# Down's low-rank inputs on the two column halves of the TensorE array, and one output-projection weight piece outside the weight ring

**Trace summary.** How to read it: one execution, slowest core, us unless ns; L and a number is a source line. 1 busy time by engine, 2 the same in 40 slices (tenths; PEclk the granted TensorE clock), 3 DMA queues, 4 the chain that set the end, 5 groups by cost and what they waited for, 6 DMA issues and landing times.

```text
span 3916.2 us, 42260 instructions; the slowest of 8 cores (3870.5 to 3916.2 us)
## 1 busy us (share of the span) xinstructions
PE 3843.2 (98%) x17770; PEld 1699.9 (43%) x17770; DVE 1009.9 (26%) x1184; ACT 671.9 (17%) x643; POOL 306.5 (8%) x574
## 2 busy tenths in 40 slices
PE   7999999999999999999999999999999999999999
PEld 3444444444444444444444444444444444444444
DVE  2522345333222421122211122211212112122114
ACT  1335553455410321000000000000000000000001
POOL 1000000000000000000000000001000010000000
PEclk8889999999999999999999999999999999999999
DMA  7464445545565544446344645347353455634444
GB/s 111 65 109 74 75 72 78 81 76 79 108 137 81 114 73 80 78 74 123 69 76 81 127 76 112 72 76 140 64 122 66 82 107 98 123 67 76 78 84 125
DMA packets 94416, 353.16 MB, mean 90 GB/s; under 512 B 10510, under 2 KB 14862, under 8 KB 88342
## 3 DMA queue, kind: packets, MB, share of 16 engines
q0 software_dynamic: 84064, 293.38, 45.2%
q1 hardware_dynamic: 10166, 57.07, 4.6%
HBM read 631.02 MB, written 12.73 MB: 164 GB/s over the span
## 4 chain that ended last, share of the span: by engine, by line
PE 94%; DVE 2%; ACT 2%; issue 1%; DMA 1%; DVEq 0%; POOL 0%; ACTq 0%; POOLq 0%
PE PS L620 67%; PE PS L855 18%; PE PS L683 3%; PE PS L640 2%; PE PS L896 1%; PE PS L810 1%; PE PS L839 1%; ACT GU L1020 1%; DVE ACC L1101 1%; PE PS L823 1%; DMA HOMEL<-wstream 1%; PE PS L709 0%; DVE XB L1230 0%; ACT L1003 0%; DVE GU L1191 0%
## 5 line engine op out<-in xcount | busy, mean ns | idle before, releaser
L620 PE MATMUL PS<-XA,RINGF 128*128 128x512 bf16 x4224 | 921.9, 379 | 6.4 <-ACT GU L1020 6.4
L620 PE MATMUL PS<-U,RINGA 128*128 128x512 bf16 x3200 | 711.4, 387 | 0.0
L620 PE MATMUL PS<-XB,RINGF 128*128 128x512 bf16 x2944 | 642.8, 379 | 6.5 <-ACT GU L1020 6.5
L620 PEld LDWEIGHTS PS<-XA,RINGF 128*128 128x128 bf16 x4224 | 408.9, 98 | 510.3 <-issue 24.9
L620 PEld LDWEIGHTS PS<-U,RINGA 128*128 128x128 bf16 x3200 | 317.9, 99 | 393.3 <-issue 67.5
L620 PEld LDWEIGHTS PS<-XB,RINGF 128*128 128x128 bf16 x2944 | 284.6, 98 | 362.6 <-issue 24.9
L855 PE MATMUL PS<-RINGF,GU 128*128 128x512 bf16 x1672 | 365.9, 380 | 16.4 <-DVE XB L1230 9.3
L620 PE MATMUL PS<-XA,RINGA 128*128 128x512 bf16 x1664 | 377.6, 392 | 0.0
L511 POOL DMA_DIRECT2D RINGF<-wstream x352 | 188.0, 537 | 2363.4 <-PE PS L896 1191.6
L1101 DVE TENSOR_TENSOR ACC<-ACC,PS 128x1024 f32<-128x1024 f32 (+1 forms) x104 | 118.2, 1136 | 709.4 <-PE PS L823 494.5
L1020 ACT ACTIVATE GU<-PS 128x1024 bf16<-128x1024 f32 x44 | 45.1, 1025 | 1386.7 <-PE PS L896 1386.7
(11 more groups left out here) (146 smaller groups left out, 1999.8 us busy)
## 6 DMA issues: line engine op xcount, KB each, us to landing
RINGF<-wstream POOLq DMA_DIRECT2D x304, 512.0 KB, 6.4
RINGA<-wstream POOLq DMA_DIRECT2D x96, 640.0 KB, 7.1
RINGA<-wstream POOLq DMA_DIRECT2D x52, 512.0 KB, 6.2
XB<-x1t SPq DMA_DIRECT2D x16, 1024.0 KB, 15.1
RINGF<-wstream POOLq DMA_DIRECT2D x40, 384.0 KB, 4.6
XA<-x1t SPq DMA_DIRECT2D x12, 1024.0 KB, 15.2
ACC<-xn SPq DMA_DIRECT2D x8, 1024.0 KB, 31.2
out<-ACC SPq DMA_DIRECT2D x8, 1024.0 KB, 3.8
```

The source lines that it names most:

```text
L620: mm = e.matmul(PS[s][:, n0:n0 + HALF], buf[:, o + k * 128:o + k * 128 + 128], rhs(k)[:, n0:n0 + HALF], start=(k == 0), stop=(k == kb - 1 ...
```

**Timings so far.**

| What | Value |
|---|---|
| Median of three runs | 3881.72 us |
| The profiled execution's own time, its span (core 2) | 3917.71 us, 3916.2 us |
| Spans of the cores in it | 3870.5 to 3916.2 us |
| TensorE busy | 3843.2 us, 98% |
| VectorE, ScalarE, GpSimd busy | 1009.9, 671.9, 306.5 us |
| Chain that ended last: TensorE, VectorE, ScalarE | 94%, 2%, 2% |
| Line 810 (`dqa`), share of that chain | 1% |
| HBM read | 631.02 MB |

**Computes.**

```python
out = einsum('bsh,ho->bso', left * right, Wo) + bo            # output projection, 2560 -> 2048
x = layernorm(x + out)
def _fused_linear(x, W, qa, qb, scale, w):
    out = x @ W.T
    a = einsum('th,krh->tkr', x, qa)                          # rank inputs: 8 * 8 = 64 rows per expert
    b = einsum('tkr,khr->tkh', a, qb)
    return out + scale * einsum('tkh,tk->th', b, w)
def expert(...):                                              # 8 of them, and a shared one without rank part
    xe = x + w @ muW.T
    gate = silu(_fused_linear(xe, gW, gqa, gqb, gs, w))
    up = _fused_linear(xe, uW, uqa, uqb, us, w)
    return _fused_linear(gate * up, dW, dqa, dqb, ds, w)      # "down", 1408 -> 2048
```

**Patch.** The `dqa` weights lose their zero padding: each expert's piece is 128x64 per k block and not 128x128. The two experts' matmuls of one k block and one half of the tokens stand one behind the other, expert 0 into PSUM partitions 0 to 63 and expert 1 into 64 to 127. The loop therefore goes over k outside and over the experts inside, and each step waits for the product of the second expert. The number of matmuls stays 44 for each pair of experts.

The last weight piece of the output projection, `("wo", 3, 3)`, gets a space of its own, HOMEW, where the GL buffers lay, and it is loaded ahead of chunk 1's pieces, once the last left-times-right product is done.

```diff
             def dqa(ins, f=f, h=h):
-                a = np.zeros((KB_I, 128, 128), np.float32)
-                a[:, :, h * 64:h * 64 + 64] = gf(ins, "L0_ffn_down_qa", f).reshape(64, II).T.reshape(
-                    KB_I, 128, 64)
-                return a.transpose(1, 0, 2).reshape(128, KB_I * 128)
-            P.append((("dqa", p, h), 128, KB_I * 128, dqa))
+                a = gf(ins, "L0_ffn_down_qa", f).reshape(64, II).T.reshape(KB_I, 128, 64)
+                return a.transpose(1, 0, 2).reshape(128, KB_I * 64)
+            P.append((("dqa", p, h), 128, KB_I * 64, dqa))
...
+        HOME_W = at("HOMEW", 2560, BF16, O_XB + 24576)
...
+                elif key == ("wo", NC_ - 1, 3):
+                    where[key] = (HOME_W, 0, None)
+                    landed[key] = (homew_in, 16)
...
             for c in range(NC_):
-                for i in range(4):
-                    load(("wo", c, i), ("wo", c, i) if i < 3 else
-                         ("wo", c, 3) if c < NC_ - 1 else ("wo3", NT - 1))
+                if c == 1:
+
+                    e.wait_ge(lr_ready, KB_H)
+                    load(("wo", NC_ - 1, 3))
+                for i in range(4 if c < NC_ - 1 else 3):
+                    load(("wo", c, i), ("wo", c, i) if i < 3 else ("wo", c, 3))
...
                     for h in (0, 1):
                         wait_piece(e, ("dqa", p, h))
-                        buf, o, _ = where["dqa", p, h]
-                        for k in range(KB_I):
-                            e.wait_ge(gu_ready, gu_nth(2 * p + h, k))
-                            for n0 in (0, HALF):
-                                mm = e.matmul(PS[s][:, n0:n0 + HALF], buf[:, o + k * 128:o + k * 128 + 128],
+                    for k in range(KB_I):
+                        e.wait_ge(gu_ready, gu_nth(2 * p + 1, k))
+                        for n0 in (0, HALF):
+
+                            for h in (0, 1):
+                                buf, o, _ = where["dqa", p, h]
+                                mm = e.matmul(PS[s][h * 64:h * 64 + 64, n0:n0 + HALF],
+                                              buf[:, o + k * 64:o + k * 64 + 64],
                                               gu_(2 * p + h, k)[:, n0:n0 + HALF],
-                                              start=(h == 0 and k == 0), stop=(h == 1 and k == KB_I - 1))
+                                              start=(k == 0), stop=(k == KB_I - 1))
                     mm.then_inc(ready[s], 1)
```

More of the change, by code:

```diff
@@ L343, in build_kernel @@
         homex_in = [sem("homex_in%d" % i) for i in range(4)]
+        homew_in = sem("homew_in")
         x0_in = [sem("x0_in%d" % i) for i in range(8)]
```

**Predicted.** TensorE, busy 98% of the span and 94% of the chain, was taken to bound the kernel. Terms: 18 - 1 + 6.5 = 23.5 us, and 3881.7 - 23.5 = 3858 us, range 3850 to 3867 us.

**Outcome.** Run time went down by 0.58%.

The changed kernel takes 0.9942 of the time before, with a 95% interval of 0.9922 to 0.9961. Before is 3882.05 us (median of four runs), so that is 22.5 us less, between 15.1 and 30.3. The changed kernel's runs took 3858.52 to 3860.6 us.

A forecast was written before the change was run, and what follows sets the result against it.

The forecast's parts named there:

- The step that sized the pairs: Down's rank inputs: 22 side-by-side steps of 0.219 us plus 0.1, so 9.6 falls to about 5.0 us per pair.
- the four matmuls on row halves: Existing row-half pairs in the kernel: four such matmuls take 0.54 us where four single ones would take 0.88.
- 0.1 us for entering and leaving: Row-half pairs: the 0.1 us above two full steps, taken as the cost of entering and leaving.
- The step that kept this on the path: Around the rank inputs: last product ends 2163.8, wanted about 2165.0; next addition about 2168.4, input lands 2167.2; saving stays.
- The 1 us taken off for an input that lands late: Next input's first addition: only about 1 us of margin, so 1 us off for cores where it is late.
- The step on the projection's last weight piece: Output projection: loaded early, the piece saves the 5.35 us wait and about 2 us of slow matmuls; 6.5 counted.
- half a us for the LayerNorm's smaller slack: Projection: 6.5 of 7 us counted because the first tile's LayerNorm then has less slack.
- 18: Rank inputs of down: 4.6 us less per pair of experts, four times, 18 us in all.

**Why the prediction was right, with one term too large and one left out.**

Forecast was 3858 us (3850 to 3867), 23.5 us less than before; measured were 22.5 us less (15.1 to 30.3), with runs of 3858.5 to 3860.6 us. Faster was given 0.89.

**The main cause is that two matmuls run at once.** With the two experts' rank inputs on the two column halves of the array, one behind the other in the program, their 44 matmuls take 4.89 us per pair of experts where they took 9.62, four times, 18.9 us. With everything else of the change in place but the halves not next to each other they took 8.79 us and the kernel 3874.25 and 3875.25 us. With the halves alone and the weight piece as before it took 3865.0 to 3868.5 us, with the piece alone 3875.9 to 3877.7.

**The step that sized the pairs** was near: 5.0 us was forecast and 4.89 measured. It took the four matmuls on row halves, 0.54 us, and read from them 0.1 us for entering and leaving. That reading was wrong. 22 steps of 0.216 us are 4.75, 0.14 less than measured, but the 44 full-width matmuls before also took 0.12 more than their steps (9.62 against 9.50), and 64 full-width ones take 13.92 where the steps are 13.82. So 0.1 us belongs to each such group in the chain, whatever its shape, and the halves add some 0.02 to it. The Trainium skill, TensorEngine Tiling (Array Packing), "Theoretical Speedup", gives up to twice the speed for a dimension of 64 or less. This trace agrees: 9.62 / 4.89 = 1.97. "Key Properties" of the same page of the Trainium skill says that changing the mode drains the engine. In this trace the first step takes 0.24 us (0.23 before) and the others 0.216, so little of it is seen.

**The step that kept this on the path** held: the last product did not make the matmuls wait, and the next input's addition still begins 2.8 us after them. The 1 us taken off for an input that lands late was not needed: where the clock did not fall, the time from one pair's rank inputs to the next pair's was 520.5 to 520.7 us with the halves and 525.3 before, so 4.6 to 4.8 us were kept each time. In its place something that the prediction did not have took 2.6 us. Shortly behind the rank inputs TensorE waits 2 us for VectorE, in both kernels, and behind that wait the granted clock was at times 0.83 over 10 us and not 1.00, 1.7 us lost each time. That happened 2.75 times per core in the kernel after and 1.25 times before. With the halves alone it was 2.5 times, and the spans averaged over the cores fell by 16.9 us and not by 18.9.

**The step on the projection's last weight piece was mis-sized:** 6.5 us were counted, 4.3 came on average (4.7 on core 0; 5.4 by the medians of the kernel with this part alone). The prediction read a wait of 5.35 us and the half clock behind it as both gone, with half a us for the LayerNorm's smaller slack. That wait was of one core, and the cores had 3.1 to 5.4 us, 4.4 on average. And the first tile's LayerNorm takes longer (1251.97 to 1258.31 us, 6.3 us) than the matmuls of the next tile (4.3 us). The old DMA wait and the slow matmuls behind it had covered that. Now it shows as a wait of 2.3 us, and on five of eight cores the clock falls behind it again. With ScalarE's table load of 1.28 us moved out of that chain the wait was 0.99 us and the clock fell on none of the eight cores.

Terms as measured: 18.9 - 2.6 + 4.3 = 20.6 us, inside the interval; the spans averaged over the cores fell by 21.9 us, and no run shows where the last 1.3 us come from. That the total was only 1 us off is in part luck: 18 was 0.9 low and the 1 us taken off was not needed, the projection was 2.2 high, and the 2.6 us of the clock were left out.

**What stays open:** why the clock falls behind one pair's wait and not behind another's. The kernels with narrow matmuls had the drop 22, 20 and 20 times of 24 (20 also with the halves apart, in 8.79 us), the two with padded weights 10 and 8 times. But with the weight piece alone all eight cores had it behind the first pair and none behind the second and third, with the same matmuls ahead of it. So the kind of matmul alone does not decide. The time from pair to pair differs between these kernels too, and no run varied it by itself or filled the wait to see whether the drop goes.

**What to carry to other kernels.**

Two matmuls whose outputs have 64 rows each can go on the two column halves, next to each other in the program. Padding them with zeros to 128 took twice the array time here, and the order of the loops is what brought the gain (1.97 times as fast as neighbours, 1.09 apart). When a wait is removed, follow the chain that ran in its shadow (here the first LayerNorm with its table load) and take off only what remains, and look whether the clock falls behind the new wait as it did behind the old. Where the engine is 98% busy, read short waits for what follows them too: here 2.3 us of waiting cost 4.0 on five of eight cores.

**What the runs showed of the hardware that was not expected.**

- Matmuls on one column half overtook those on the other. With 22 on one half followed by 22 on the other, the second half's first three started at 2122.44, 2122.68 and 2122.89 us, the first half's last three at 2122.65, 2122.86 and 2123.08; the fourth ran beside the very last of the first half, and these four pairs together brought 9.62 down to 8.79 us. The Trainium skill, TensorE: Matmul & The Clock Gate, "The mechanism", has matmuls in strict order of the program in start and end. This trace differs for column halves in the starts, and the total agrees: four steps of 0.216 us fewer are 0.86 us, and 0.83 were saved.
- The granted clock fell to half speed for some matmuls behind a wait of 2.0 to 2.3 us, but not each time: on 5 of 8 cores at the same place of the same run, where the projection's last column chunk took 44.4 us with it and 42.7 without. In the kernel with the weight piece alone it fell on 8 of 8 cores behind the first pair of experts and on none behind the second and third, and behind a wait of 0.99 us at the projection on none of 8.
- A weight load of 64 columns took 106 to 110 ns against 95 to 98 for 128 columns. Two of them and two matmuls still fitted in each step of 0.216 us.
